# A post-norm attention and BitNet feed-forward layer on 8 cores: quantised rows stored untransposed and loaded through a transposing DMA, with a later bias load and a new order of VectorE work

### What does this kernel compute?

```python
def _L0_attn_ref(X, Wq, bq, Wk, bk, Wv, bv):       # X: 16 x 2048 x 1024
    q = jnp.einsum('bte,fe->btf', X, Wq) + bq
    k = jnp.einsum('bte,fe->btf', X, Wk) + bk
    v = jnp.einsum('bte,fe->btf', X, Wv) + bv
    scores = jnp.einsum('bie,bje->bij', q, k) / math.sqrt(E)
    scores = jnp.where(j > i, -jnp.inf, scores)
    attn = jax.nn.softmax(scores, axis=-2)
    return jnp.einsum('bij,bje->bie', attn, v)

def act_quant(x):                                  # per token
    scale = 127.0 / jnp.clip(jnp.max(jnp.abs(x), axis=-1, keepdims=True), 1e-05)
    return jnp.clip(jnp.round(x * scale), -128, 127) / scale
def weight_quant(w):                               # ternary
    scale = 1.0 / jnp.clip(jnp.mean(jnp.abs(w)), 1e-05)
    return jnp.clip(jnp.round(w * scale), -1, 1) / scale

def _L0_ffn_ref(x, w1, conv_w, conv_b, w2):        # bit_linear: einsum of the quantised x and w
    h = bit_linear(x, w1)                          # 1024 -> 4096
    h = depthwise conv over tokens, 3 taps, padding 1, + conv_b
    h = jax.nn.silu(h)
    return bit_linear(h, w2)                       # 4096 -> 1024

x = _layernorm(x + _L0_attn_ref(x, ...), axis=-1)
x = _layernorm(x + _L0_ffn_ref(x, ...), axis=-1)
```

### Which lines change?

- The quantised block is stored as rows (s_xq). The TensorE transposes, the two ScalarE copies and their semaphores are gone; XQ has two buffers. SyncE loads each chunk of 512 tokens with one transposing DMA in place of four plain ones; the last chunk starts one token earlier, and the matmul skips that column.
- The hidden value of token 0 is made once, by 256 one-column matmuls in iteration 30 of the attention and one VectorE operation, from a small transposing DMA of 16 rows; it goes into the carries that GpSimd's edge copy reads, which now runs for the first 32 slots too.
- SyncE loads the v bias only after the q and k weights and the tokens, and the first residual rows and staged weights only after the v weights too. The v product of block 0 runs in iteration 0.
- VectorE's order in an attention iteration: row maximum, a weight tile, row bias, v add, reciprocal, a weight tile, token maximum, value scaling, rest of the quantisation, residual.
- VectorE's order in a slot: dequantise n, right tap n-1, then max and min of n-3 (was: max and min of n-2, then right tap n-1). LAG is 12 (was 11), and the scale operations are a slot later.

```diff
@@ -68,7 +68,7 @@
     w1t_d = din("w1t", [32, 128, 1024]); w2t_d = din("w2t", [H, E])
     out_d = nc.dram_tensor("out", [NB, T, E], F32, kind="ExternalOutput").ap()
 
-    s_xqT = dscr("s_xqT", [NR, 128, E], BF16)
+    s_xq = dscr("s_xq", [NB * T, E], BF16)
...
@@ -96,7 +96,9 @@
     bk2 = P_("bk2", [128, ECH, 2], BF16)
     bq2 = P_("bq2", [128, ECH, 2], BF16)
     cvec = P_("cvec", [128, ECH], F32)
-    xq0 = P_("xq0", [128, ECH, 1], BF16)
+    xq0 = P_("xq0", [128, ECH, 16], BF16)
+    carries = P_("carries", [128, HCH, 2], F32)
+    m10 = P_("m10", [128, 1], F32)
     wvec = P_("wvec", [128, ECH], F32)
...
@@ -299,7 +292,7 @@
         e8, q = divmod(w - 64, 4)
         return W1q[:, e8, q * 1024:(q + 1) * 1024]
 
-    LAG = 11
...
@@ -323,8 +316,6 @@
 
     def sync_program(sp):
         sp.dma_start(out=cols[:], in_=cols_d).then_inc(cols_in, 16)
-        sp.dma_start(out=BVB[:], in_=bv_d.partition_broadcast(128)
-                     ).then_inc(bvb_in, 16)
 
...
@@ -349,6 +340,12 @@
             sp.dma_start(out=weight_tile(w)[:], in_=weight_src(w)
                          ).then_inc(wst_in[w % 4], 16)
 
+        sp.wait_ge(wqk_in[ECH - 1], 32)
+        for t in range(NT):
+            sp.wait_ge(xtile_in[t], 16)
+        sp.dma_start(out=BVB[:], in_=bv_d.partition_broadcast(128)
+                     ).then_inc(bvb_in, 16)
+        sp.wait_ge(wv_in, 16 * ECH)
         load_x(0)
         load_x(1)
         for I in range(NR):
@@ -356,25 +353,30 @@
                 load_weights(4 * I + k)
             if I >= 2:
                 load_x(I)
+            if I == NT:
+                sp.wait_ge(xq_stored[0], 16)
+                sp.dma_start_transpose(out=xq0[:], in_=s_xq[0:16, :]
+                                       ).then_inc(xq0_in, 16)
+            if I == NT + 11:
+                sp.wait_ge(m1_stored, 16)
+                sp.dma_start(out=m10[:], in_=s_m1[0:1].partition_broadcast(128)
+                             ).then_inc(m10_in, 16)
 
         def load_tokens(c):
             par = c % 2
             w = 512 if c < NC - 1 else 511
             t0 = 512 * c + 1
+            r0 = t0 + w - 512
             if c == 0:
                 sp.wait_ge(v_mm, 2 * NR)
             if c >= 2:
                 sp.wait_ge(w1_mm, HCH * (c - 1))
                 sp.wait_ge(hs_done, HCH * (c - 1))
             for p in range(2):
-                sp.wait_ge(xqT_stored[p], 16 * (2 * c + 2))
+                sp.wait_ge(xq_stored[p], 16 * min(2 * c + 3 - p, NT))
             sp.wait_ge(m1_stored, 16 if c < 3 else 32)
-            for k in range(4):
-                z = min(128, w - 128 * k)
-                sp.dma_start(out=F_xq[par][:, :, 128 * k:128 * k + z],
-                             in_=s_xqT[4 * c + k].rearrange("p (e t) -> p e t",
...
@@ -392,14 +394,11 @@
                          in_=F_xt[j % NXT][:]).then_inc(out_stored[j % NXT], 16)
 
         load_tokens(0)
-        sp.wait_ge(s_mm, NR)
-        sp.dma_start(out=F_m10[:], in_=s_m1[0:1].partition_broadcast(128)
-                     ).then_inc(xq0_in, 16)
         load_tokens(1)
         sp.wait_ge(wtern_done, 64)
...
@@ -417,10 +416,7 @@
         def v_product(g):
             t = g % NT
             for h in range(2):
-                if g == 1:
-                    pe.wait_ge(v_done, h + 1)
-                else:
-                    pe.wait_ge(u_done, min(2 * max(g, 1) + 9 + h, 64))
+                pe.wait_ge(u_done, min(2 * g + 9 + h, 64))
                 if g == 0 and h == 0:
...
@@ -491,13 +487,16 @@
                                    start=(j == 0), stop=(j == t))
                 mm.then_inc(pv_mm, 1)
 
-        def xq_transposes(g, xb):
-            pe.wait_ge(xqbf_done, g + 1)
-            for e8 in range(ECH):
-                mm = pe.transpose(out=xb[:, e8 * 128:(e8 + 1) * 128],
-                                  in_=XQ[:, e8 * 128:(e8 + 1) * 128],
-                                  identity=iden_bf[:])
-            mm.then_inc(xq_tr, 1)
+        def first_token():
+            pe.wait_ge(wtern_done, 32)
+            pe.wait_ge(xq0_in, 16)
+            for s in range(HCH):
+                for e8 in range(ECH):
+                    mm = pe.matmul(out=B[3][:, s:s + 1],
+                                   lhsT=W1q[:, e8, s * 128:(s + 1) * 128],
+                                   rhs=xq0[:, e8, 0:1],
+                                   start=(e8 == 0), stop=(e8 == ECH - 1))
...
@@ -548,9 +547,7 @@
         scores(0)
         for I in range(NR + 1):
             if I < NR - 4:
-                if I >= 4:
-                    pe.wait_ge(xqstg_done, I - 3)
-                if I >= 2:
+                if I >= 1:
                     pe.wait_ge(v_done, 2 * I)
                 u_product(2 * I + 8)
                 if I == NT:
@@ -565,20 +562,14 @@
                     pe.wait_ge(r_done, I // NT + 1)
                 u_product(2 * I + 9)
             elif I < NR:
-                pe.wait_ge(xqstg_done, I - 3)
                 pe.wait_ge(v_done, 2 * I)
             if I == NT:
                 pe.wait_ge(mwb_done, 1)
                 values(I - 1)
-            if I == 1:
-                v_product(0)
-            if 1 <= I < NR:
+            if I < NR:
                 v_product(I)
-            if I >= 3:
-                pe.wait_ge(v_done, min(2 * I + 1, 2 * NR))
-                if I == NR:
-                    pe.wait_ge(xqstg_done, NR - 3)
-                xq_transposes(I - 3, X6)
+            if I == NR - 2:
+                first_token()
             if I == NT + 8:
                 pe.wait_ge(xres_done, 2 * (I - 1))
                 turn_maxima(0, B[5])
@@ -594,25 +585,15 @@
             c, s = divmod(n, HCH)
             w = 512 if c < NC - 1 else 511
             if s == 0:
-                pe.wait_ge(xq_in[c % 2], 64 * (c // 2 + 1))
+                pe.wait_ge(xq_in[c % 2], 16 * (c // 2 + 1))
             if n >= 3:
                 pe.wait_ge(hs_done, n - 2)
             else:
-                pe.wait_ge(xqstg_done, NR - 2)
                 pe.wait_ge(xres_done, (0, 2 * NR - 1, 2 * NR)[n])
-            if c == 0:
-                if s >= 3:
-                    pe.wait_ge(h0e_done, s - 2)
-                for e8 in range(ECH):
-                    mm = pe.matmul(out=B[(7, 2, 3)[s % 3]][:, s:s + 1],
-                                   lhsT=W1q[:, e8, s * 128:(s + 1) * 128],
-                                   rhs=xq0[:, e8, 0:1],
-                                   start=(e8 == 0), stop=(e8 == ECH - 1))
-                mm.then_inc(h0_mm, 1)
             for e8 in range(ECH):
                 mm = pe.matmul(out=B[4 + (n + 2) % 3][:, 0:w],
                                lhsT=W1q[:, e8, s * 128:(s + 1) * 128],
-                               rhs=F_xq[c % 2][:, e8, 0:w],
+                               rhs=F_xq[c % 2][:, e8, 512 - w:512],
                                start=(e8 == 0), stop=(e8 == ECH - 1))
...
@@ -658,20 +636,15 @@
         for n in range(NSLOT):
             if n < NS:
                 w1_group(n)
-            if n == 1:
-                xq_transposes(NR - 2, X0)
             if n == 6:
-                pe.wait_ge(xqstg_done, NR - 1)
                 turn_maxima(1, B[0])
-            if n == 7:
-                xq_transposes(NR - 1, X1)
             step = w2_step_of(n)
             if step:
                 w2_step(*step)
-            c = scales_at(n, 3)
+            c = scales_at(n, 4)
             if c is not None:
                 max_transposes(c)
-            c = scales_at(n, 7)
+            c = scales_at(n, 8)
...
             dve.tensor_scalar(out=kb, in0=kb, scalar1=mc(KAP), scalar2=1.0 / 32.0,
...
-        def row_bias(g):
+        def row_max(g):
             t = g % NT
             if t == 0:
                 sequence_biases(g // NT)
@@ -753,6 +726,8 @@
                 dve.wait_ge(biasv_done, g)
             dve.tensor_reduce(out=mc(NMAX), in_=SC[:, 0:(NT - t) * 128], axis=AX,
                               op=ALU.max, negate=True).then_inc(nmax_done, 1)
+
+        def row_bias(g):
             dve.wait_ge(nmax_done, g + 1)
             dve.wait_ge(r_done, g // NT + 1)
             dve.wait_ge(exp_done, g)
@@ -761,11 +736,13 @@
                                      op0=ALU.subtract, op1=ALU.add
                                      ).then_inc(biasv_done, 1)
 
-        def scale_values(g):
+        def row_scale(g):
             dve.wait_ge(exp_done, g + 1)
             if g:
                 dve.wait_ge(v_scaled, g)
             dve.reciprocal(out=mc(RCOL), in_=mc(COLSUM)).then_inc(rcol_done, 1)
+
+        def scale_values(g):
             dve.wait_ge(rcol_done, g + 1)
             dve.wait_ge(v_done, 2 * g + 2)
             dve.tensor_scalar(out=v_tile(g), in0=v_tile(g), scalar1=mc(RCOL),
@@ -791,13 +768,15 @@
             dve.bn_aggr(out=mv[g % 2][:], in_=bst[:].rearrange("p a b -> p (a b)")
                         ).then_inc(amv_done, 1)
 
-        def quantise_row(g):
-            xs = XS[g % 2]
```

(160 more changed lines are left out.)

### What did one profiled run look like?

How to read it: one execution, slowest core, us unless ns; L and a number is a source line. 1 busy time by engine, 2 the same in 40 slices (tenths; PEclk the granted TensorE clock), 3 DMA queues, 4 the chain that set the end, 5 groups by cost and what they waited for, 6 DMA issues and landing times.

```text
span 1535.5 us, 29575 instructions; the slowest of 8 cores (1525.7 to 1535.5 us)
## 1 busy us (share of the span) xinstructions
PE 1442.0 (94%) x7418; PEld 665.1 (43%) x7418; DVE 1174.6 (76%) x2114; ACT 986.1 (64%) x1492; POOL 647.0 (42%) x1030
## 2 busy tenths in 40 slices
PE   4979999999999988879999999999999999999996
PEld 1534444444444433324444444444444444444442
DVE  0127676646777876889999999899899899898853
ACT  0215555525776666877768778778778778777642
POOL 5001112111112224666666566666566666545311
PEclk9979999999999999999999999999999999999998
DMA  9936878864777683110020121121021031010111
GB/s 167 191 83 165 255 235 271 266 194 137 243 265 243 238 264 95 69 35 1 28 63 34 51 63 47 37 63 56 28 63 56 29 76 42 29 56 28 56 69 41
DMA packets 82584, 170.29 MB, mean 111 GB/s; under 512 B 39120, under 2 KB 39408, under 8 KB 82416
## 3 DMA queue, kind: packets, MB, share of 16 engines
q1 hardware_dynamic: 67120, 128.54, 25.8%
q0 software_dynamic: 15296, 39.87, 10.9%
HBM read 141.11 MB, written 41.96 MB: 119 GB/s over the span
## 4 chain that ended last, share of the span: by engine, by line
PE 76%; DVE 6%; DMA 6%; issue 5%; ACT 3%; POOL 2%; DVEq 0%; SPq 0%; ACTq 0%; POOLq 0%
PE scores L650 27%; PE bank L613 22%; PE scores L463 7%; PE bank L439 7%; PE bank L488 6%; PE bank L427 5%; DMA WqB<-wq 2%; DVE F_y L909 2%; DMA STA<-w2t 1%; ACT F_g L1176 1%; ACT F_z L1164 1%; POOL F_y L1328 1%; DMA s_xln<-XS 1%; PE bank L497 1%; DMA STB<-w2t 1%
## 5 line engine op out<-in xcount | busy, mean ns | idle before, releaser
L613 PE MATMUL bank<-F_xq,W1q 128*128 128x512 bf16 (+1 forms) x2048 | 486.4, 381 | 2.0 <-DVE F_hs L900 2.0
L650 PE MATMUL scores<-W2q,F_g 128*128 128x512 fp8e4 x2048 | 477.6, 379 | 4.7 <-ACT F_g L1185 4.7
L1328 POOL TENSOR_TENSOR F_y<-F_y,F_z 128x512 f32<-128x512 f32 (+1 forms) x256 | 345.8, 1351 | 254.1 <-ACT F_z L1164 252.8
L650 PEld LDWEIGHTS scores<-W2q,F_g 128*128 128x128 bf16 x2048 | 199.7, 98 | 248.5 <-issue 9.6
L613 PEld LDWEIGHTS bank<-F_xq,W1q 128*128 128x128 fp8e4 x2048 | 198.2, 98 | 241.0 <-issue 13.2
L1156 ACT ACTIVATE F_y<-F_hs,cols 128x512 f32<-128x512 f32 x256 | 184.3, 720 | 152.6 <-DVE F_hs L900 132.2
L900 DVE TENSOR_TENSOR F_hs<-bank,F_m 128x512 f32<-128x512 f32 (+1 forms) x256 | 174.9, 683 | 48.6 <-PE bank L613 37.9
L1176 ACT ACTIVATE F_g<-F_y,cols 128x512 bf16<-128x512 f32 x256 | 183.9, 718 | 34.9 <-DVE F_y L909 34.1
L984 DVE TENSOR_TENSOR F_u<-F_g,F_sbc 128x512 int8<-128x512 bf16 x256 | 195.1, 766 | 2.1 <-ACT F_sbc L1192 2.1
L909 DVE SCALAR_TENSOR_TENSOR F_y<-F_hs,cols,F_y 128x512 f32<-128x512 f32 (+1 forms) x256 | 192.5, 752 | 1.7 <-POOL F_y L1328 1.7
L1185 ACT CAST F_g<-F_u 128x512 bf16<-128x512 int8 x256 | 154.7, 605 | 50.1 <-DVE F_u L984 49.8
(11 more groups left out here) (138 smaller groups left out, 1488.8 us busy)
## 6 DMA issues: line engine op xcount, KB each, us to landing
STA<-w1t SPq DMA_DIRECT2D x64, 512.0 KB, 6.5
STA<-w2t SPq DMA_DIRECT2D x48, 512.0 KB, 6.9
XS<-x SPq DMA_DIRECT2D x32, 512.0 KB, 4.8
s_xln<-XS POOLq DMA_DIRECT2D x32, 512.0 KB, 4.9
F_xt<-s_xln SPq DMA_DIRECT2D x32, 512.0 KB, 3.3
out<-F_xt SPq DMA_DIRECT2D x32, 512.0 KB, 2.6
XT<-xt POOLq DMA_DIRECT2D x32, 256.0 KB, 18.0
s_xqT<-XQG POOLq DMA_DIRECT2D x32, 256.0 KB, 3.4
```

The lines of the kernel that those rows point to most:

```text
L613: mm = pe.matmul(out=B[4 + (n + 2) % 3][:, 0:w], lhsT=W1q[:, e8, s * 128:(s + 1) * 128], rhs=F_xq[c % 2][:, e8, 0:w], start=(e8 == 0), sto ...
L650: mm = pe.matmul(out=B[2 * (j % 2) + h][:], lhsT=F_g[:, grow(c, cs), t * 128:(t + 1) * 128], rhs=W2q[:, cs, h * 512:(h + 1) * 512], start= ...
L1328: pool.tensor_tensor(out=y, in0=y, in1=F_z[n % 2][:, a:512], op=ALU.add).then_inc(tap0_done, 1)
```

### How long did it take before?

| | us |
|---|---|
| time, median of 3 runs (lowest to highest) | 1537.3 (1536.38 to 1540.54) |
| the profiled execution: its time, and its span on the slowest core | 1537.12, 1535.5 |
| TensorE matmul busy | 1442.0 (94%) |
| VectorE busy | 1174.6 (76%) |
| ScalarE busy | 986.1 (64%) |
| GpSimd busy | 647.0 (42%) |
| spans of the eight cores | 1525.7 to 1535.5 |

### Faster or slower?

The kernel now needs 1.6% more time.

The changed kernel takes 1563.6 us (median of 4, 1560.8 to 1566.5) where the kernel before took 1538.3 us (median of 4): ratio 1.0164, 95% interval 1.014 to 1.0188. It is slower by 1.6%, outside the forecast range of 1494 to 1542 us. The medians of the experiments are over the executions in which no die ran slower at a lower clock, and each ratio is to the kernel before as it ran beside them (1535.6 us; 1537.3 us beside the last two). The profiled execution has a span of 1562.3 us on its slowest core, core 5; the eight cores span 1542.9 to 1562.3 us, wider apart than before.

A forecast was written before the change was run, and what follows sets the result against it. TensorE was taken to bound attention and the later slots, the elementwise engines the first 43 feed-forward slots. The terms -18 - 5 + 4 - 6 - 7 + 6 = -26 gave 1512 us, range 1494 to 1542.

The forecast's parts named there:

- The first slots: First 43 feed-forward slots: dropped one-column VectorE work and its waits give 0.2 us a slot, -7; longer LAG +1.
- The transposes: Attention: 256 TensorE transposes at 78 ns make 20 us, 16 outside the bound stretch, about -18; VectorE waits ahead of them -5.
- TensorE sets the pace in attention: Attention: TensorE was taken as the engine that sets the pace, so its removed transposes would count as time gained.
- The start: Kernel start: 1.5 MB of bias and residual rows leave the stretch of full DMA traffic before the token tiles, -7.
- Token 0: Token-0 matmuls become one block: 256 narrow matmuls take 6.4 us, partly inside idle time, +4.
- The transposing load: Handover from attention to feed-forward: 1 MB through one transposing DMA is exposed, +6 over the plain loads, no row pricing it.
- The feared case: Handover: transposing load several times slower, first chunk 50 to 60 us instead of 12, about 1555 us; slower overall had 0.18.

The follow-up runs named there:

- the other form of the min: Changed kernel with running max and min written as scalar_tensor_tensor (times 1.0, then max or min): 1781 us in a single execution.

### Why was the prediction wrong?

The forecast was 1512 us, from a sum of -26 us; the kernel came out at 1563.6 us against 1538.3. The main cause is the new VectorE order in the feed-forward slots. The forecast gave that order no term, and counted these slots as a gain of 6 us. With the order alone put back (and the LAG of 11 that goes with it) the changed kernel took 1533.5 us, equal to the kernel before as it ran beside it (ratio 0.9997 for 1.0164, about 26 us). The second cause is the row bias behind a staged weight tile in the attention: with that alone put back it took 1542.9 us (ratio 1.0071, about 14 us). With both put back it took 1516.3 us, ratio 0.987.

- **The first slots, forecast -7 and +1 us, measured +22.** The failing step summed what VectorE no longer does (0.2 us a slot) and took the pace from its busy share, 26.3 of 30 us. The -7 by itself measured about nothing: with the old order put back and the one-column work still gone, the stretch took 116.1 us for 116.3, since the slot is a round of 2.48 us (right tap, SiLU, max, min, next tap) in which that work has no part. And the step never asked when GpSimd's left add runs. In the old order the dequantisation, which reads PSUM, lies under the add, and max and min come as it ends or after it. In the new one the right tap waits for the add (1.13 us in every second slot), and the max behind it meets the next add and takes 1.49 us for 0.41. Two slots take 6.15 us in place of 5.0: 138.3 us for 116.3 ahead of the first w2 step. VectorE's busy time in the 30 us window fell meanwhile from 26.3 to 24.6 us, as fewer slots fit into it: the busy share gave no sign of the loss. The longer lag by itself is part of this stretch (one slot, 44 for 43) and was not tried apart.
- **The attention with no term for its order.** The forecast took TensorE to set the pace and gave the reordering nothing. With the bias behind a weight tile, each exponential hangs on a weight load, that load on the store of a residual row that SyncE waits for ahead of it, and that store on the norm behind the last exponential: a round of 16.3 us on the slowest core, against iterations of 14.8 before. The lead of 8.1 us at the first scores had gone by block 15. With the bias moved ahead these iterations took 14.9 us there; over the eight cores the averages are 14.8 before, 15.3 changed and 14.4 with the bias moved ahead.
- **The transposes, forecast -18 and -5 us, measured about -8 on the slowest core.** They went from TensorE, but there little of it showed. With both orders put back, iterations 4 to 15 took 14.7 us for 14.8, though 0.6 us of transposes had left each: the chain of that core runs through SyncE's queue and the weight loads. On the other seven cores these iterations fell from between 14.6 and 15.0 us to between 13.9 and 14.3, and on three of them, at 13.9, the chain was TensorE's nearly throughout. In the second half, blocks 17 to 28, the slowest core took 156.2 us for 158.4, so 2 us for eleven blocks, and no core gained more than 4.5 us. So two steps failed here: "TensorE sets the pace in attention" does not hold on the core that sets the time, though its TensorE was busy 97% of 95 to 320 us, and where it holds, a block gave back less than the 0.8 us forecast for its transposes and the waits ahead of them (most iterations 13.9 us for 14.3).
- **The start, forecast -7: measured about -9**, by the first scores at 74.3 us (both orders back) for 83.3. Right, a little low. Another 9 us came in the next four blocks, 58.2 us for 67.5, which the forecast had not foreseen (the other cores had taken 60.2 to 67.4 us there); what share of them is the v product's new place was not tried.
- **Token 0, forecast +4: about +6.** The block of 256 one-column matmuls took 7.8 us (544.4 to 552.2), 0.9 of it idle, and 6.8 us with both orders back, near the 6.4 us forecast from 64 two-column ones; with both orders back the interval from scores 30 to scores 31 grew from 12.7 to 19.0 us.
- **The transposing load, forecast +6: about 0 net in the changed kernel, 2 to 4 with both orders back.** In the changed kernel the wait for the first w1 matmul after the issue shrank from 13.1 us (569.3 to 582.4) to 8.4 us (572.6 to 581.0), but the token maxima queued behind it delayed the first dequantisation: 6.9 us behind the first matmul where it was 2.3. With both orders back the first matmul came 15.2 us behind the issue and the first dequantisation 19.0, where they had come after 13.1 and 15.4. The feared case, a load several times slower, did not come: in the changed kernel all eight 1 MB loads landed in 6.5 to 13.5 us, in the other kernels read in 5.9 to 15.4.

The start and the first four blocks (-18), token 0 (+6) and all other iterations (-8) leave the first w1 matmul 19.9 us earlier with both orders back; so the change without its two reorderings gains about 20 of the forecast 26 us, though by other terms, and the change as it stood loses 25 us.

The Trainium skill, page "SBUF — State Buffer", section "Who interferes with whom", says that a VectorE instruction with two SBUF inputs contends with a GpSimd instruction that reads SBUF, while one with at most one SBUF input outside the two-port modes does not, and that the later one blocks fully. The trace agrees: under the left add the dequantisation with one input in PSUM took 0.68 us as elsewhere, the max with two SBUF inputs 1.49 us for 0.41 (it ended 0.29 us behind the add), and the other form of the min 1.75 us for 0.68.

What stays open: why the order alone costs only 11 us in the kernel before (1546.6 us, 2.65 us a slot, no max held in the first 31 slots). Leaving out the added edge copies changed nothing (two slots still 6.15 us), and in the kernel before with the new order the held max (1.50 us) and the turns of long and short slots (4.9 and 1.9 us) came in just behind the slots with one-column work. That points at this work as the brake on the left add. But the operations at the end of the first 32 slots come there too, and no run put the one-column work back alone, so it is argued, not shown.

### What carries over to other kernels?

Before a reorder, lay the timelines of the two engines side by side and see which operation will lie under the other engine's: an order is priced by waits and holds, not by busy time. An operation ahead of a latency-bound one should not itself wait for a DMA, and where loads are issued in order behind a store's completion, write the whole round down once; if it is as long as the iteration, time saved on the busiest engine is not time gained. Ask it of the slowest core: the chain of another core can look different.

### What did the runs show of the hardware?

- VectorE's plain max, and the min in the other instruction form, were held when they started about 0.1 to 0.2 us behind GpSimd's left add of 1.3 to 1.4 us: 1.49 us for 0.41, and 1.75 for 0.68. So was the quantisation of a row to int8, 1.80 us for 0.75, which started 0.02 us behind a left add and has a single tensor input:

```profile
597.72 1.26 POOL L1287 TENSOR_TENSOR F_y<-F_y,F_z 128x511 f32<-128x511 f32 x1
597.74 1.80 DVE L790 TENSOR_SCALAR XQ<-XS,misc 128x1024 int8<-128x1024 f32 x1 [0.18 <-DVE misc L786]
```

- In the changed kernel a transposing load of 512 x 1024 bf16 occupied SyncE's queue for 4.4 to 11.4 us, median 6.4, and landed 6.5 to 13.5 us after issue, median 8.7. What stands behind it in the program waits for the first of these:

```profile
L378 SPq DMA_TRANSPOSE F_xq<-s_xq x8: 4436/6422/11351, 572.6 to 1266.5; - x8
...
DMA to landing us min/median/max: 6.5/8.7/13.5
```

- Narrow matmuls with their weight loads stayed cheap in bulk: 256 one-column matmuls in 7.8 us, 30 ns each.
